# Global attention: output sums and outputs in separate steps, statistics straight from x, k four steps later

## The diff under test

Denominators (`sums`) stay at a block's step, which itself becomes 46, 52, 53, 54 instead of 45, 46, 52, 53; the reciprocal follows two steps after it and the output three. `den` and `o_rows` get a buffer for each of the four blocks, and ScalarE copies 9 of 32 columns per head out of the bank. The copy `xs` goes: statistics and normalisation read x directly, in halves at steps of their own. Of k, the product moves from step -26 to -20, its parts from -23 to -19; h's transpose, q, q's parts and v each move one step later.

```diff
-    def vector_apply(self, v, g, par, src, out_free):
+    def vector_apply(self, v, g, par, src, out_free, blocks=range(NB)):
...
             if causal:
-                STATS, APPLY, H_T, Q, K, V = -32, -30, -28, -27, -26, -20
+                STATS, MOMENTS, APPLY = (-32, -31), -30, (-29, -28)
+                H_T, Q, K, V = -27, -26, -20, -19
                 QS = KS = None
-                PARTS = -26, -23
-                O, ON_T, PROJECT = (45, 46, 52, 53), 60, 61
+                PARTS = -25, -19
+                O, ON_T, PROJECT = (46, 52, 53, 54), 60, 61
             else:
-                STATS, APPLY, H_T, Q, QS, K, KS, V = -32, -29, -28, -27, -26, -25, -24, -17
+                STATS, MOMENTS, APPLY = (-32, -31), -31, (-29, -29)
+                H_T, Q, QS, K, KS, V = -28, -27, -26, -25, -24, -17
...
+                def sums(g, b):
+                    step, n0 = self.sum_step, 6 * b
+                    total = o_rows[:, b, :, HD]
+                    d0, d1, d2 = (den[:, b, i, :] for i in range(3))
...
+                    pl.tensor_tensor(d0, away[:, b, :], number(f"masked_{b}"), ALU.mult).then_inc(step.sem, 1)
...
+                    pl.tensor_tensor(d2, d2, d0, ALU.add).then_inc(step.sem, 1)
...
                         for b in range(NB):
                             for d, _ in in_slot(s, O[b]):
                                 if d in there and causal:
+                                    sums(g + d, b)
+                            for d, _ in in_slot(s, O[b] + 3):
+                                if d in there and causal:
                                     output(g + d, b)
...
-                def stats(g):
-                    v.wait_ge(n.out_ready.sem, n.out_ready.at(g, 0))
-                    v.tensor_scalar(xs[:, :, :], slot(X, g, first), 1.0, None, ALU.mult)\
-                        .then_inc(self.xs_ready.sem, 1)
-                    v.wait_ge(self.xs_ready.sem, self.xs_ready.at(g, 1))
-                    n.vector_blocks(v, xs, range(0, NB // 2))
...
+                def stats(g, half):
+                    blocks = range(NB // 2) if half == 0 else range(NB // 2, NB)
+                    if half == 0:
+                        v.wait_ge(n.out_ready.sem, n.out_ready.at(g, 0))
+                    n.vector_blocks(v, slot(X, g, first), blocks)
...
                 def inverse(g, b):
-                    v.wait_ge(self.out_step.sem, self.out_step.at(g, 10 * b + 6))
-                    v.wait_ge(self.inverse.sem, self.inverse.at(g, b))
-                    v.reciprocal(den[:, 3 + b % 2, :], den[:, 2, :]).then_inc(self.inverse.sem, 1)
+                    v.wait_ge(self.sum_step.sem, self.sum_step.at(g, 6 * b + 6))
+                    v.wait_ge(self.on_ready.sem, self.on_ready.at(g, b + 1 - NB))
+                    v.reciprocal(den[:, b, 3, :], den[:, b, 2, :]).then_inc(self.inverse.sem, 1)
...
-                            for d, _ in in_slot(s, O[b] + 1 if causal else O[b]):
+                            for d, _ in in_slot(s, O[b] + 2 if causal else O[b]):
...
-                    act.wait_ge(self.on_ready.sem, self.on_ready.at(g, b - 1))
-                    copy(o_rows[:, b % 2, :], m_bank[:, :]).then_inc(self.o_moved.sem, 1)
+                    act.wait_ge(self.on_ready.sem, self.on_ready.at(g, b + 1 - NB))
+                    copy(o_rows[:, b, :, :], m_bank[:, :].rearrange("p (h c) -> p h c", c=PANE)[:, :, 0:HD + 1]).then_inc(self.o_moved.sem, 1)
```

More of the change, by code:

```diff
@@ L117, in vector_apply @@
         v.wait_ge(self.rstd_ready.sem, self.rstd_ready.at(g, 1))
-        for b in range(NB):
+        for b in blocks:
             v.tensor_scalar(self.out[:, par, b, :], src[:, b, :], self.mean[:, b:b + 1],
@@ L1278, in __init__ @@
         self.norm = before.norm if before else Norm(ctx, nc, "global_norm")
-        self.xs_ready = sig("xs_ready", 1)
         self.hT_ps = sig("hT_in_psum", 1)
@@ L1301, in __init__ @@
         self.o_ps = sig("o_in_psum", NB)
-        self.out_step = sig("out_step", NB * 10 - 2 if self.causal else NB)
+        self.out_step = sig("out_step", NB * 4 - 2 if self.causal else NB)
         self.on_ready = sig("on_ready", NB)
@@ L1319, in __init__ @@
             self.away_ready = sig("away_ready", 1)
+            self.sum_step = sig("sum_step", NB * 6)
             self.inverse = sig("inverse", NB)
@@ L1338, in emit @@
             m16 = m_bank[:, :].bitcast(BF16)
-            xs = sb("xs", [P, NB, DIM])
             hT = sb("hTs", [P, SEQ])
@@ L1353, in emit @@
             oT = sb("oT", [P, 2, GROUPS, SEQ])
-            den = sb("den", [P, 5, HEADS])
+            den = sb("den", [P, NB, 4, HEADS])
             on = sb("on", [P, NB, HEADS, HD])
@@ L1365, in emit @@
                 ot = sb("ot", [P, 2, HEADS, HD])
-                o_rows = sb("o_rows", [P, 2, SEQ])
+                o_rows = sb("o_rows", [P, NB, HEADS, HD + 1])
                 ones_rows = sb("ones_rows", [ROWS + 1, P], BF16)
@@ L1383, in emit @@
             if causal:
-                STATS, APPLY, H_T, Q, K, V = -32, -30, -28, -27, -26, -20
+                STATS, MOMENTS, APPLY = (-32, -31), -30, (-29, -28)
+                H_T, Q, K, V = -27, -26, -20, -19
                 QS = KS = None
-                PARTS = -26, -23
-                O, ON_T, PROJECT = (45, 46, 52, 53), 60, 61
-            else:
-                STATS, APPLY, H_T, Q, QS, K, KS, V = -32, -29, -28, -27, -26, -25, -24, -17
+                PARTS = -25, -19
+                O, ON_T, PROJECT = (46, 52, 53, 54), 60, 61
+            else:
+                STATS, MOMENTS, APPLY = (-32, -31), -31, (-29, -29)
+                H_T, Q, QS, K, KS, V = -28, -27, -26, -25, -24, -17
                 PARTS = -25, -20
                 O, ON_T, PROJECT = (51, 52, 53, 54), 55, 56
-            MOMENTS = STATS + 1
             A, B, EXP, TIMES_V, FLOOR = -8 if causal else -7, 7, 8, 13, 7
@@ L1434, in _ @@
                     pl.sem_inc(s.sem, s.credit())
-                for s in fresh(*((self.vsum_step, self.out_step, self.on_ready) if causal else
+                for s in fresh(*((self.vsum_step, self.sum_step, self.out_step, self.on_ready) if causal else
                                  (self.qk_ready, self.moved))):
@@ L1499, in output @@
                     pl.wait_ge(self.o_moved.sem, self.o_moved.at(g, b + 1))
                     pl.wait_ge(self.away_ready.sem, self.away_ready.at(g, 1))
+                    pl.wait_ge(self.on_ready.sem, self.on_ready.at(g, b + 1 - NB))
+                    pl.wait_ge(self.inverse.sem, self.inverse.at(g, b + 1 - NB))
+                    pl.tensor_tensor(d0, away[:, b, :], number(f"masked_{b}"), ALU.mult).then_inc(step.sem, 1)
+                    pl.wait_ge(step.sem, step.at(g, n0 + 1))
+                    pl.tensor_tensor(d0, d0, total, ALU.add).then_inc(step.sem, 1)
@@ new lines, in sums @@
+                    pl.wait_ge(step.sem, step.at(g, n0 + 2))
+                    pl.tensor_tensor(d1, d0, number("1e-6"), ALU.add).then_inc(step.sem, 1)
+                    pl.wait_ge(step.sem, step.at(g, n0 + 3))
+                    pl.tensor_tensor(d1, d1, number("1e-8"), ALU.mult).then_inc(step.sem, 1)
+                    pl.wait_ge(step.sem, step.at(g, n0 + 4))
+                    pl.tensor_tensor(d2, d1, number("keys"), ALU.mult).then_inc(step.sem, 1)
+                    pl.wait_ge(step.sem, step.at(g, n0 + 5))
@@ L1501, in output @@
+                    pl.tensor_tensor(d2, d2, d0, ALU.add).then_inc(step.sem, 1)
+                def output(g, b):
+                    o = o_rows[:, b, :, 0:HD]
+                    bc = lambda t: t.unsqueeze(2).broadcast_to([P, HEADS, HD])
+                    n0 = 4 * b
+                    u, w = ot[:, 0, :, :], ot[:, 1, :, :]
                     pl.wait_ge(self.vsum_step.sem, self.vsum_step.at(g, 3))
+                    pl.wait_ge(self.sum_step.sem, self.sum_step.at(g, 6 * b + 6))
                     pl.wait_ge(self.on_ready.sem, self.on_ready.at(g, b))
-                    pl.wait_ge(self.inverse.sem, self.inverse.at(g, b))
@@ L1505, in output @@
-                    pl.tensor_tensor(d0, away[:, b, :], number(f"masked_{b}"), ALU.mult)\
+                    pl.tensor_tensor(u, vsum[:, 0, :, :], bc(den[:, b, 1, :]), ALU.mult)\
                         .then_inc(self.out_step.sem, 1)
                     pl.wait_ge(self.out_step.sem, self.out_step.at(g, n0 + 1))
-                    pl.tensor_tensor(d0, d0, sums, ALU.add).then_inc(self.out_step.sem, 1)
-                    pl.wait_ge(self.out_step.sem, self.out_step.at(g, n0 + 2))
-                    pl.tensor_tensor(d1, d0, number("1e-6"), ALU.add).then_inc(self.out_step.sem, 1)
@@ L1511, in output @@
[L1511 to L1516, removed]
@@ L1517, in output @@
-                    pl.tensor_tensor(u, vsum[:, 0, :, :], bc(d1), ALU.mult).then_inc(self.out_step.sem, 1)
-                    pl.wait_ge(self.out_step.sem, self.out_step.at(g, n0 + 7))
                     if b < NB - 1:
@@ L1521, in output @@
```

(54 more changed lines are left out.)

## What the kernel has to compute

```python
def _custom_softmax(a):
    a = jnp.clip(a, -100.0, 100.0)
    m = jnp.max(a, axis=-1, keepdims=True)
    e = jnp.exp(a - m)
    p = e / (jnp.sum(e, axis=-1, keepdims=True) + 1e-06)
    p = p + 1e-08
    return p / jnp.sum(p, axis=-1, keepdims=True)
...
x = x + 0.5 * _L0_ffn_ref(_layernorm(x), ...)     # mixture of experts
x = x + _L0_attn_ref(_layernorm(x), ...)          # causal, _custom_softmax
x = x + 0.5 * _L0_ffn_ref(_layernorm(x), ...)
x = x + 0.5 * _L1_ffn_ref(_layernorm(x), ...)     # local attention and gated layers
x = x + _L1_attn_ref(_layernorm(x), ...)          # rotary, plain softmax
x = x + 0.5 * _L1_ffn_ref(_layernorm(x), ...)
```

## The kernel as it stood

| | us |
|---|---|
| median of 3 runs | 7639.21 (7636.23 to 7644.91) |
| the profiled execution | 7640.19 |
| its span | 7638.1 |
| PE busy | 6411.8 (84%) |
| VectorE (DVE) busy | 5174.2 (68%) |
| ScalarE (ACT) busy | 3713.9 (49%) |
| GpSimd (POOL) busy | 3008.6 (39%) |

### Profiler output for the unedited kernel

One profiled execution on the slowest core, in us unless ns is written; L12 is line 12 of the kernel. 1 busy time (PEld: TensorE's weight loads), 2 busy tenths in 40 slices (PEclk: granted clock), 3 DMA queues, 4 the chain that ended last, 5 costly groups with the idle time before them and its releaser, 6 DMA issues. The chain is left out here.

```text
span 7638.1 us, 129637 instructions
## 1 busy us (share of the span) xinstructions
PE 6411.8 (84%) x43200; PEld 3688.1 (48%) x43200; DVE 5174.2 (68%) x11837; ACT 3713.9 (49%) x9544; POOL 3008.6 (39%) x3244
## 2 busy tenths in 40 slices
PE   7998688888799978887888885999996888878887
PEld 4555344444355545555456652333333555545654
DVE  4555677777655557776577755777775777567765
ACT  2222466665522225555266641666664555346652
POOL 0000323233200007776188832222214777358870
PEclk9999777787799989999999997999998999999999
DMA  1000212121100000001011111222221000101101
GB/s 38 1 1 4 55 39 54 38 55 38 34 1 1 1 26 22 21 21 22 21 23 24 23 25 36 55 58 55 56 50 36 22 21 21 25 20 23 25 22 43
DMA packets 166593, 220.03 MB, mean 29 GB/s; under 512 B 83055, under 2 KB 127802, under 8 KB 160698
## 3 DMA queue, kind: packets, MB, share of 16 engines
q1 hardware_dynamic: 164026, 210.17, 11.6%
q10 hardware_dynamic: 1920, 1.57, 0.1%
HBM read 96.87 MB, written 37.75 MB: 18 GB/s over the span
## 5 line engine op out<-in xcount | busy, mean ns | idle before, releaser
L1042 ACT ACTIVATE loc_probs_s<-loc_s,loc_tops 128x128 f32<-128x128 f32 x2048 | 735.5, 369 | 579.3 <-DVE loc_tops L933 575.7
L806 POOL TENSOR_TENSOR loc_rn<-loc_ss,common_minus_half 128x16 f32<-128x16 f32 x256 | 747.9, 2921 | 242.5 <-DVE loc_ss L887 242.5
L1609 DVE TENSOR_REDUCE rotary_tops<-rotary_a 128x1 f32<-128x512 f32 x1024 | 647.2, 683 | 207.2 <-PE rotary_a L1910 207.1
L826 POOL TENSOR_TENSOR loc_probs_s<-loc_probs_s,loc_rs 128x512 f32<-128x512 f32 x512 | 532.3, 1040 | 317.3 <-DVE loc_rs L937 317.3
L325 ACT ACTIVATE moe_sg<-moe_g 128x512 f32<-128x512 f32 x448 | 267.6, 597 | 753.3 <-PE moe_u L371 752.9
L1609 DVE TENSOR_REDUCE causal_tops<-causal_a 128x1 f32<-128x128 f32 (+3 forms) x1024 | 467.2, 485 | 234.4 <-PE causal_a L1913 233.5
L1773 ACT ACTIVATE rotary_pT<-rotary_b 128x512 f32<-128x512 f32 x1024 | 537.0, 604 | 129.0 <-PE rotary_b L1940 128.9
L265 DVE TENSOR_TENSOR moe_h<-moe_sg,moe_u 128x512 f32<-128x512 f32 x448 | 304.8, 686 | 432.9 <-ACT moe_sg L325 432.9
L1161 PE MATMUL loc_s<-loc_kT,loc_qT 128*64 128x256 f32 x4096 | 550.1, 392 | 0.0
L128 POOL TENSOR_TENSOR moe_norm_rstd<-moe_norm_veps,common_minus_half 128x4 f32<-128x4 f32 x32 | 32.2, 1008 | 1300.8 <-DVE moe_norm_veps L111 1300.8
L369 PE MATMUL moe_g<-moe_hTs,stage_wup 128*128 128x512 f32 (+1 forms) x896 | 484.7, 623 | 38.2 <-DVE moe_h L265 37.9
(11 more groups left out here) (263 smaller groups left out, 15572.3 us busy)
## 6 DMA issues: line engine op xcount, KB each, us to landing
loc_v_early<-loc_vs SPq DMA_DIRECT2D x448, 128.0 KB, 2.3
causal_q_rows<-causal_q_held SPq DMA_DIRECT2D x48, 384.0 KB
causal_k_rows<-causal_k_held SPq DMA_DIRECT2D x48, 384.0 KB
rotary_q_rows<-rotary_q_held SPq DMA_DIRECT2D x48, 384.0 KB
rotary_k_rows<-rotary_k_held SPq DMA_DIRECT2D x48, 384.0 KB
causal_k_held<-causal_parts SPq DMA_DIRECT2D x80, 128.0 KB, 6.2
rotary_k_held<-rotary_parts SPq DMA_DIRECT2D x80, 128.0 KB, 2.9
ffn_shifted<-stage_Y SPq DMA_DIRECT2D x64, 128.0 KB
```

Source lines behind the costliest of these rows:

```text
L806: pl.tensor_tensor(rn[:, t, :], ss[:, :], W["minus_half"][:, 0:2 * LH], ALU.pow)\
L826: pl.tensor_tensor(p_, p_, rs[:, k, :].unsqueeze(2).broadcast_to([P, UH, BAND]), ALU.mult)\
L1042: act.activation(probs[:, k % 4, j, :], s_bank[k % 2][:, j * BAND:(j + 1) * BAND], ACT.Exp, bias=top[:, k, j:j + 1], accum_out=sums[:, k, ...
L1609: v.tensor_reduce(tops[:, par, b, h:h + 1], a_bank[a % 3][:, 0:keys], AX.X, ALU.max, negate=True).then_inc(self.top.sem, 1)
```

## Measured

New time over old: 0.9879, so faster.

The kernel after the change took 7547.32 us (median of 4 runs, 7535.74 to 7551.48), the kernel before 7637.72 us beside it: a ratio of 0.9879, with a 95% interval of 0.9862 to 0.9896. It is 90 us faster; the prediction was 7588 us, with 7552 us as the fast end of its range.

The account below looks back on a forecast made before the run. TensorE (942 of 1100 us busy) and VectorE (830) were taken to bound the causal stage together, neither free to run ahead. Of 82 plus 13, 95 us removed, 51 would reach the end (48 causal, 3 rotary): 7588 us, range 7552 to 7622.

Parts of the forecast that it names:

- VectorE's waits for the denominators would go: Causal stage: VectorE's 66.7 us of waits for GpSimd, up to 1.81 us each, nearly all go, 82 us over the stage.
- a little over half of the removed time (51 of 95 us) would reach the end: Whole kernel: 51 us gained, 48 us in the causal stage over 16 sequences and some 3 us in the rotary stage.
- the copy of x and the spread statistics are worth some microseconds: Both stages: dropping the copy saves 0.42 us per sequence, 13 us in all; spread statistics shorten bank holds and bursts, unsized.
- the later k could hold TensorE: Slower case, chance 0.05: k's four-step delay and the later second half of normalised x cost 4 us per sequence, about 7700 us.
- the wait that was named: Slower case: the first scores wait for k's rows because k comes four steps (9.8 us) later.
- the sum: Total of removed time: 82 us of denominator waits and 13 us of copies, 95 us, of which 51 us count.

## Review

### Why the prediction was right about the direction and too small

The main cause is the split of GpSimd's denominators from its outputs: the denominators come at once, the outputs three steps later, and VectorE's reciprocal two steps behind the denominators. With the split alone on the schedule of before the kernel took 7535 us; with everything but the split it took 7644 us, against 7642 us of the kernel before. Most of what the split saves is TensorE's busy time at a low clock. Over the causal stage TensorE was busy 1080.2 us at a mean granted clock of 0.78 before and 1014.0 us at 0.83 with the split alone, for nearly the same number of matmuls: 66 of the 97 us by which the stage became shorter.

- **That VectorE's waits for the denominators would go: right.** They were 66.7 us in 1100 us of the causal stage, and none is left. The longest was 2.1 us, not the 1.81 us that the prediction read from one sequence; both are shorter than a step of 2.45 us. The longer ones, 1.8 us in that sequence, came from GpSimd's queue: a block's denominators stood behind the whole output of the block before. With the outputs moved and the reciprocal left one step behind the denominators, no wait was over 0.8 us and the kernel took 7548 us, against 7535 us with the split complete. These two times can't be told apart beyond the noise, so that the later reciprocal brings anything is not shown.
- **That a little over half of the removed time (51 of 95 us) would reach the end, since TensorE's own work remains: wrong.** Some of VectorE's wait did reappear as waiting for scores, as forecast (205.8 us in 1030 us, where it was 184.8 in 1100). But the step took TensorE's busy time as fixed. With the whole change it fell over the causal stage from 1080.2 us at a mean granted clock of 0.78 to 1017.6 us at 0.84, 63 of the 77 us that the stage lost. Before, TensorE fell idle while VectorE stood at the reciprocal (0.47 us of work in 2.45 us), and then ran 10 to 12 us at a granted clock of 0.51, busy almost without a gap. The clock has two levels, 1.2 and 2.4 GHz, and this is the lower. With useless matmuls put where TensorE had been idle, and VectorE's waits left in place (72.7 us in 1030 us), the kernel took 7576 us instead of 7642. The clock stayed at 1.00 behind two of the waits, in the places where it had been 0.51. So a large share of what the waits cost was not the waiting but the half-speed work behind it. The split gives back a part of it: of three half-speed stretches in a sequence, two behind output blocks and one behind the statistics, one behind the output blocks is left with the split alone.
- **That the copy of x and the spread statistics are worth some microseconds: right, and more than forecast for the rotary stage.** That stage became 11.5 us shorter where 3 were predicted. With the statistics and the copy alone put back the kernel took 7566 us instead of 7547, 19 us in both stages by the medians and 15 by the ratios to the kernel before, with intervals that just overlap.
- **That the later k could hold TensorE: the wait that was named did not come, and the schedule cost time all the same.** From 830 to 1860 us TensorE has no wait for k's rows. On the schedule of before, with the split and the spread statistics, the kernel took 7520 us, so the moved schedule costs 27 us, which the sum had at nothing. One wait grew with it: k's spread over rows is now in flight when the maxima are sent beside q, and TensorE and its weight loads wait 39.6 us for them in 1030 us, against 8.8 us with the schedule of before. That this wait is the 27 us is not shown: with the statistics of before the schedule cost 31 us (7535 to 7566 us), while the wait was 14.9 us against 10.8. What the schedule costs stays open.

In steps of one part at a time the medians go from 7642 us to 7535 us by the split, to 7520 us by the statistics and to 7547 us by the schedule. That these steps add up to the change proves nothing, as they begin and end at its two kernels; and the step by the statistics is within the noise of these runs. The parts are not independent: without the split, the statistics and the schedule together change nothing in the time that could be measured. What the waits would cost at a full clock is still open too; in the run with the useless matmuls and in that with the split alone the period was the same, 71.7 us, by different ways: one with the waits at a clock of 0.95, the other without them at 0.86.

On the clock the Trainium skill, "TensorE: Matmul & The Clock Gate", section "Part 1: The HAM clock gate", says that a hardware monitor "sets K/N based on how busy the PE has been recently", with half and full rate as the two states. The trace agrees: steps at 0.50 and at 1.00, with means between only where a stretch holds a change. Its section "Loop structure matters more than you think" shows TensorE going cold over waits for DMA; here a wait for another engine did the same.

On the maxima's DMA the Trainium skill, "DMA: Bandwidth & Descriptors", section "Issuing engines are not separate DMA queues", says that transfers from different engines run on the same 16 DMA engines and interleave. The trace agrees that they meet, but in one sequence of the kernel after the small one did not slip in between: the first packet of a 12 KB transfer, issued by ScalarE 4.01 us after k's spread, started 6.00 us after its issue, behind the start of k's last large packet, and TensorE waited 1.47 us for it. With no spread in flight, at 1397.06, the first packet started 1.37 us after the issue.

### What to carry to other kernels

When an engine's stall leaves TensorE idle, price it with the granted clock of the stretch behind it as well as with the wait: here 2.5 us with little work were followed by 10 to 12 us at half speed. Operations that one engine only needs later should not stand in a queue ahead of those that another engine waits for. When a large load is moved to a looser step, look at which small DMA it will then meet, and measure the move by itself: here the moved schedule cost 27 us, and the wait that stood out in one trace was small in another kernel that paid as much.

### What the runs showed of the hardware that was not expected

Adding 84 matmuls of no use to each sequence made the kernel 62 us faster by the ratio (0.9919 of 7642 us). TensorE's granted clock stayed at 1.00 behind two of the waits for the denominators, where it had been 0.51, and its mean over one sequence was 0.95 instead of 0.78. And four waits for a small operation, 5.3 us in a sequence of 78.5 us, were followed by two of the sequence's three half-speed stretches; the third came behind the statistics. The clock can also differ from one sequence to the next: two in a row of the kernel after, with the same matmuls, ran at 0.76 and 0.98.
